# Overlapping the pair boundaries of a three-level feed-forward stage: transposes and one first layer issued inside the preceding pair's last level

## The chip, the cores and the metric

The kernel runs on one core of one Trainium2 chip. TensorE does the matrix products and the transposes, VectorE (DVE), ScalarE (ACT) and GpSimd (POOL) the elementwise work, SyncE (SP) issues DMAs. Each engine works through its own list of instructions in order; engines meet at semaphores only. The metric is the device time of one execution in microseconds.

## The reference, cut to what matters

The input is 8 sequences of 512 tokens with 128 features. Four blocks follow each other, each added to its input: attention, a gated feed-forward block, a block of linear attention with a three-level feed-forward, and a mixture of experts. The change is in the feed-forward of the third block and the start of the fourth:

```python
x = x + _linear_attn_with_memory(layernorm(x, ln1_g, ln1_b), wq, wk, wv, wo)
h = layernorm(x, ln2_g, ln2_b)
for l in range(LEVELS):                      # LEVELS = 3
    h = gelu(h @ cms_w1[l] + cms_b1[l]) @ cms_w2[l] + cms_b2[l]    # 128 -> 512 -> 128
return x + h
...
# fourth block, on its own layer norm of x: router first
logits = _gelu(xf @ router_w1 + router_b1) @ router_w2 + router_b2
topk_p, topk_i = jax.lax.top_k(softmax(logits), 2)
```

## The kernel before, in words

A sequence is four tiles of 128 tokens. The stage of the change ("third stage", prefix `c3`) takes the 8 sequences in four pairs, b = 0, 2, 4, 6, with k = 0, 1 for the two sequences of a pair. All its semaphores (`c3_*`) count upwards over the whole stage.

For a pair, each engine has a list written out by hand:

- GpSimd, `c3(b)`: the layer norm of both sequences (two operations each, lines 551 and 553), written to `d_xn[:, k]`; then, once ScalarE has evacuated the transposes, the low half of the split operand `hTr[:, k, 1]` (line 702, semaphore `c3_h`); then four additions into `X` (lines 705 and 708). The norm of a sequence waits only for the transposes of the sequence before it (`c3_tr`), so GpSimd does the next pair's norms as soon as it is through with the additions of this pair.
- TensorE, `c3_turn(b)`: four transposes for each k into bank k of PSUM. Then for each level `c3_first(b, lev, 0)`, `c3_first(b, lev, 1)`, `c3_second(b, lev, 0)`, `c3_second(b, lev, 1)`. A `c3_first` is 12 products of 512 columns into banks 2 to 5 (line 1931); for level 0 it waits for `c3_h`, and each of its four chunks waits until ScalarE has read the bank it writes (`c3_g`). A `c3_second` is 16 products of 512 columns (line 1940), or in the last level 32 products of 128 columns (line 1946), into bank 6 + k; it waits for all of its Gelu outputs that it reads.
- ScalarE, `c3_turned(b)`: two evacuations for each k (lines 1503, 1504), which wait for the transposes and for the `c3_first` that last reads `hTr[:, k, 0]` (`c3_w1`). Then four Gelus for each level and k (line 1512).
- VectorE, `c3_next(b, lev, k)`: two operations that make the operand of the next level (lines 1130, 1132); after the last level `c3_out(b, k)`: the addition into `X` and the statistics of the tokens.

The pair b = 4 (`routing`) also carries the router of the first four sequences: VectorE's `half_scale(0)` (a reciprocal, line 1037, after ScalarE's square root `half_root(0)`, line 1518, which needs two loads of activation tables, one before and one after it), the norms `r_norm(0)` to `r_norm(3)` (four tile operations each, line 1043), TensorE's `r_turn` and `r_hidden`, ScalarE's `r_evacuate` and `r_gelu`, and GpSimd's `moved(0)`: four subtractions (line 646), each waiting for one `r_norm`, and four additions (line 648); it stands in GpSimd's list between the norms and the low halves of the pair b = 6. The pair b = 6 (`sorting`) holds the routing decisions and `sort(0)` on VectorE; its end releases the first scatters of GpSimd (line 662). After the stage come the second half's router, its sort, and the experts.

Of the kernel before, what the change touches and what calls it, by code (L numbers as in the profile page):

```python
# [11 lines left out]
ACT = mybir.ActivationFunctionType  # L12
# [4 lines left out]
NSEQ = 8  # L17
# [3 lines left out]
LEVELS = 3  # L21
# [58 lines left out]


HSEQ = NSEQ // 2
RANK_BANK = (0, 7)
ROUTED_0, ROUTED = 5, 5 + 5 * (NSEQ // 2)
HT = NT // 2
# [121 lines left out]
def need(eng, sem, value):  # L207

    if not isinstance(value, int) or value > 0:
        eng.wait_ge(sem, value)  # L210
# [36 lines left out]
def build(nc, x, early, late, experts, seconds, out):  # L247
    with ExitStack() as ctx:
        S = {n: ctx.enter_context(nc.semaphore(n)) for n in SEMAPHORES}
# [4 lines left out]
        PS = ctx.enter_context(nc.psum_tensor("PS", [P, 8, 512], F32))  # L254
# [36 lines left out]
        def we(name):  # L291
            a, z = EARLY_AT[name]
            return WE[:, a:z]
# [5 lines left out]
        ident = we("ident")  # L299
# [483 lines left out]
        def _(dve):  # L783
# [255 lines left out]
            def r_norm(t):  # L1039
                dve.wait_ge(S["ln_rs"], 13 + t // HSEQ)  # L1040
                for j in range(TILES):
                    n = TILES * t + j
                    last = dve.tensor_scalar(xnb[t][:, j], X[:, n], MV[:, 0, n, 0:1], RS[:, 0, n:n + 1],
                                             ALU.subtract, ALU.mult)
                last.then_inc(S["r_xn"], 1)
# [82 lines left out]
            def c3_next(b, lev, k):  # L1128
                dve.wait_ge(S["c3_w2"], 3 * b + 2 * lev + k + 1)
                dve.tensor_scalar(hTr[:, k, 0], PS[:, 6 + k, :], we("cb2")[:, lev:lev + 1], None, ALU.add).then_inc(S["c3_uhi"], 1)  # L1130
                dve.wait_ge(S["c3_uhi"], 2 * b + 2 * lev + k + 1)
                dve.scalar_tensor_tensor(hTr[:, k, 1], PS[:, 6 + k, :], we("cb2")[:, lev:lev + 1],
                                         hTr[:, k, 0].bitcast(F32), ALU.add, ALU.subtract).then_inc(S["c3_w2e"], 1)
# [15 lines left out]
            for b in range(0, NSEQ, 2):  # L1149
                routing, sorting = b == HSEQ, b == NSEQ - 2  # L1150
                if sorting:
                    routes_0()
                    hots(0)
                for lev in range(LEVELS - 1):
                    if routing and lev == 0:
                        half_scale(0)
                    if routing:
                        r_norm(2 * lev)
                    c3_next(b, lev, 0)
                    c3_next(b, lev, 1)  # L1160
                    if routing:
                        r_norm(2 * lev + 1)
                    if sorting and lev == 0:
                        sort(0)
                c3_out(b, 0)
                c3_out(b, 1)
                if b == HSEQ - 2:
                    half_variance(0)
# [161 lines left out]
        def _(act):  # L1330
# [163 lines left out]
            act.wait_ge(S["w_late"], 16)  # L1494
            act.activation(swc, wl("shw"), ACT.Tanh, scale=0.5).then_inc(S["k_sw"], 1)

            def c3_turned(b):
                for k in (0, 1):
                    t = b + k
                    act.wait_ge(S["c3_tr"], t + 1)  # L1500
                    need(act, S["c3_h"], t - 1)
                    need(act, S["c3_w1"], 12 * b - 4 + 4 * k)
                    act.activation(hTr[:, k, 0], PS[:, k, :], ACT.Identity, scale=we("ln2_g"), bias=we("ln2_b"))
                    act.activation(d_hT[:, k], PS[:, k, :], ACT.Identity, scale=we("ln2_g"), bias=we("ln2_b"))\
                        .then_inc(S["c3_hT"], 1)

            def c3_gelu(b, lev, k):
                need(act, S["c3_w2"], 3 * b + 2 * lev + k - 1)
                for c in range(HC):
                    act.wait_ge(S["c3_w1"], 12 * b + 8 * lev + 4 * k + c + 1)  # L1510
                    bias = we("cb1")[:, 4 * lev + c:4 * lev + c + 1]
                    act.activation(d_G[:, k, SEQ * c:SEQ * (c + 1)], PS[:, 2 + c, :], ACT.Gelu_apprx_tanh, bias=bias)\  # L1512
                        .then_inc(S["c3_g"], 1)

            def half_root(h):
                part = slice(HT * h, HT * (h + 1))
                act.wait_ge(S["ln_var"], 12 + h)
                act.activation(SD[:, part], v1[:, part], ACT.Sqrt).then_inc(S["ln_sd"], 1)
# [9 lines left out]
                act.activation(HS[:, t], PS[:, t if t < HSEQ else 2 + t % 2, :], ACT.Gelu, bias=wl("gb")).then_inc(S["r_g"], 1)  # L1528

            for b in range(0, NSEQ, 2):  # L1530
                c3_turned(b)
                if b == HSEQ:
                    half_root(0)
                for lev in range(LEVELS):
                    for k in (0, 1):
                        if b == HSEQ and lev == LEVELS - 1:
                            r_evacuate(2 * k, k)
                            r_evacuate(2 * k + 1, k)
                        c3_gelu(b, lev, k)
                if b == HSEQ:  # L1540
                    for t in range(HSEQ):
                        r_gelu(t)
# [98 lines left out]
        def _(pe):  # L1641
            def turn(bank, src, k, eye):

                for j in range(TILES):
                    last = pe.transpose(PS[:, bank, P * j:P * (j + 1)], src[:, k, j], eye)
                return last
# [256 lines left out]
            pe.wait_ge(S["w_late"], 16)  # L1903
            eye = wl("lident")

            def c3_turn(b):
                for k in (0, 1):
                    t = b + k
                    pe.wait_ge(S["c3_xn"], t + 1)
                    need(pe, S["c3_hT"], t - 1)  # L1910
                    if b == NSEQ - 2:
                        pe.wait_ge(S["r_g"], k + 1)
                    turn(k, d_xn, k, ident).then_inc(S["c3_tr"], 1)

            def c3_first(b, lev, k):
                if lev == 0:
                    pe.wait_ge(S["c3_h"], b + k + 1)
                else:
                    pe.wait_ge(S["c3_w2e"], 3 * b + 2 * (lev - 1) + k + 1)
                if b + lev + k == 0:  # L1920
                    pe.wait_ge(S["c1_xp"], NSEQ)
                for c in range(HC):
                    need(pe, S["c3_g"], 12 * b + 8 * lev + 4 * k + c - 3)
                    if b == NSEQ - 2 and lev + k == 0:
                        if c < 2:
                            pe.wait_ge(S["r_g"], c + 3)
                        if c == 3:
                            pe.wait_ge(S["r_v"], 1)
                    at = 512 * lev + P * c
                    for n, (pw, px) in enumerate(PASSES):  # L1930
                        last = pe.matmul(PS[:, 2 + c, :], CWr[:, pw, at:at + P], hTr[:, k, px], start=n == 0, stop=n == 2)  # L1931
                    last.then_inc(S["c3_w1"], 1)
# [18 lines left out]
            def r_turn(t):  # L1951
                pe.wait_ge(S["r_xn"], t + 1)
                need(pe, S["r_xT"], t - 1)
                turn_tiles(t % 2, xnb[t], eye).then_inc(S["r_tr"], 1)
# [22 lines left out]
            def r_ranks(h):  # L1977

                pe.wait_ge(S["so_oh"], h + 1)
                width, bank = (2 * HT + 1) * EXPERTS, RANK_BANK[h]  # L1980
                pe.matmul(PS[:, bank, 0:width], triB, oh[:, h].rearrange("p i e -> p (i e)"), start=True, stop=False)
                for i in range(2 * HT):
                    last = pe.matmul(PS[:, bank, EXPERTS * (i + 1):width].rearrange("p (i e) -> p i e", e=EXPERTS), onesB,
                                     oh[:, h, i:i + 1].to_broadcast([P, 2 * HT - i, EXPERTS]), start=False, stop=i == 2 * HT - 1)
                last.then_inc(S["so_pf"], 1)

            for b in range(0, NSEQ, 2):
                routing, sorting = b == HSEQ, b == NSEQ - 2
                c3_turn(b)
                if sorting:  # L1990
                    for t in range(HSEQ):
                        r_logits(t)
                for lev in range(LEVELS):
                    c3_first(b, lev, 0)
                    if routing and lev == 2:
                        r_turn(2)
                        r_turn(3)
                    c3_first(b, lev, 1)
                    if sorting and lev == 0:
                        r_ranks(0)  # L2000
                    c3_second(b, lev, 0)
                    if routing and lev == 2:
                        for t in range(HSEQ):
                            r_hidden(t)
                    c3_second(b, lev, 1)
                    if routing and lev == 1:
                        r_turn(0)
                        r_turn(1)
# [273 lines left out]
```

## Time and profile before

| what | value |
|---|---|
| median of 3 runs | 1011.79 us (1010.87 to 1013.54) |
| the profiled execution's own time | 1014.94 us |
| its span in the trace | 1013.1 us |
| TensorE's mean granted clock over the span | 0.915 of full speed |
| third stage in the trace | about 376 to 562 us |
| TensorE busy over the whole span | 78% |

The times of rows are microseconds from the start of the span of that one execution. A busy share says how full an engine is, and not whether the end waits for it; for that the order in time and the idle stretches with what ended them are read. The granted clock is given as a share of full speed: 1.00 is 2.4 GHz and 0.50 is 1.2 GHz; a value between is a mean over a stretch with both.

### The profile page before, as it was taken

To read this page: it belongs to the slowest core of one execution; us is meant where nothing else is said; L and a number is where in the kernel's file an instruction comes from. 1 tells how busy PE (TensorE), PEld (TensorE's weight loads), DVE (VectorE), ACT (ScalarE), POOL (GpSimd) and SP (SyncE) were. 2 spreads that over 40 slices of the span, in tenths; PEclk is the share of its full clock that TensorE was granted. 3 is DMA by queue.
4 is the path that set the end of the run, shared out by engine and by line. 5 is a ranking of instruction groups with operands and counts; after the bars stand their busy time and mean duration, and the time that the engine had idled before them with its cause. 6 is when DMAs were issued, how large, how long until landed. Compare 5 with 4: busy or idle time off the path is not lost. (4 is left out here: it accounts for less than half of the span.)

```text
span 1013.1 us, 13076 instructions
## 1 busy us (share of the span) xinstructions
PE 787.8 (78%) x3904; PEld 543.1 (54%) x3904; DVE 602.4 (59%) x1503; ACT 566.8 (56%) x1000; POOL 486.1 (48%) x436
## 2 busy tenths in 40 slices
PE   7799997587888869999999757766573778767577
PEld 4588886344444436766777535544432444444255
DVE  6622333558877881224334578779765788787555
ACT  5744455544554215544644248967673888788533
POOL 1311202336543674314335765437774777457750
PEclk9899999799999989999989768787796999999789
DMA  9940000000000000000001534565656675543124
GB/s 346 425 111 1 0 1 1 1 1 0 1 1 1 0 1 1 1 1 0 1 1 34 180 82 118 186 180 168 214 180 188 184 220 160 186 131 108 50 76 127
DMA packets 75921, 92.91 MB, mean 92 GB/s; under 512 B 24032, under 2 KB 61920, under 8 KB 73808
## 3 DMA queue, kind: packets, MB, share of 16 engines
q1 hardware_dynamic: 65248, 65.87, 20.4%
q0 software_dynamic: 10464, 25.66, 8.0%
q8 instruction: 32, 0.52, 0.2%
q10 hardware_dynamic: 144, 0.59, 0.2%
q14 instruction: 33, 0.27, 0.1%
HBM read 45.95 MB, written 46.13 MB: 91 GB/s over the span
## 5 line engine op out<-in xcount | busy, mean ns | idle before, releaser
L757 POOL DMA_INDIRECT KEEP<-moved,small x96 | 103.4, 1077 | 78.8 <-issue 49.2
L2055 PE MATMUL PS<-TEMP,KEEP 128*128 x320 | 115.0, 502 | 32.8 <-ACT TEMP L1568 32.1
L662 POOL DMA_INDIRECT slots<-KEEP,small x96 | 102.9, 1072 | 46.4 <-issue 27.1
L1568 ACT ACTIVATE TEMP<-PS 128x512 f32<-128x512 f32 (+2 forms) x92 | 51.7, 562 | 93.4 <-DVE TEMP L1189 92.8
L2055 PEld LDWEIGHTS PS<-TEMP,KEEP 128*128 128x128 f32 x320 | 66.4, 223 | 60.1 <-issue 44.9
L1512 ACT ACTIVATE KEEP<-PS,TEMP 128x512 f32<-128x512 f32 x96 | 64.5, 689 | 55.5 <-PE PS L1931 54.4
L608 POOL TENSOR_TENSOR KEEP<-KEEP 128x1024 f32<-128x1024 f32 x32 | 63.7, 2005 | 52.3 <-PE PS L1849 50.5
L1931 PE MATMUL PS<-TEMP_R 128*128 128x512 f32 x288 | 78.9, 433 | 8.0 <-POOL TEMP_R L702 8.0
L2075 PE MATMUL PS<-KEEP,TEMP 128*64 128x128 f32 x480 | 39.4, 304 | 55.5 <-ACT KEEP L1600 24.7
L1931 PEld LDWEIGHTS PS<-TEMP_R 128*128 128x128 f32 x288 | 58.9, 207 | 25.2 <-POOL TEMP_R L702 8.9
L2075 PEld LDWEIGHTS PS<-KEEP,TEMP 128*64 128x64 f32 x480 | 28.6, 149 | 76.2 <-ACT KEEP L1600 35.4
L1849 PE MATMUL PS<-KEEP,TEMP 128*128 128x512 f32 x128 | 61.0, 604 | 9.6 <-DVE TEMP L948 8.2
L2044 PE MATMUL PS<-WL,KEEP 128*128 128x257 f32 (+1 forms) x128 | 48.8, 520 | 21.3 <-ACT TEMP L1568 12.7
L1581 ACT ACTIVATE KEEP<-PS,TEMP 64x128 f32<-64x128 f32 x160 | 57.6, 360 | 5.7 <-PE PS L2075 4.0
L1130 DVE TENSOR_SCALAR TEMP_R<-PS,TEMP 128x512 fp32r<-128x512 f32 x16 | 12.0, 752 | 76.3 <-PE PS L1940 76.3
L1940 PE MATMUL PS<-KEEP,TEMP 128*128 128x512 f32 x128 | 56.3, 593 | 0.0
L1189 DVE COPY TEMP<-PS 128x256 f32<-128x256 f32 (+1 forms) x92 | 43.9, 477 | 17.9 <-PE PS L2055 10.4
L1287 DVE SCALAR_TENSOR_TENSOR KEEP<-KEEP,small 128x256 f32<-128x256 f32 (+1 forms) x64 | 26.6, 415 | 43.3 <-DMA KEEP<-moved,small 36.7
L1651 PE MATMUL PS<-WL,TEMP 128*128 128x128 f32 x256 | 43.4, 315 | 10.4 <-DMA TEMP<-slots 5.8
L948 DVE TENSOR_TENSOR TEMP<-PS,KEEP 128x1024 f32<-128x1024 f32 x32 | 38.9, 1217 | 13.8 <-PE PS L1849 13.1
L1651 PEld LDWEIGHTS PS<-WL,TEMP 128*128 128x128 f32 x256 | 34.8, 162 | 22.8 <-issue 19.8
L2044 PEld LDWEIGHTS PS<-WL,KEEP 128*128 128x128 f32 x128 | 27.2, 230 | 36.3 <-ACT TEMP L1568 16.6
(270 smaller groups left out, 1889.9 us busy)
## 6 DMA issues: line engine op xcount, KB each, us to landing
slots<-LX SPq DMA_DIRECT2D x14, 1024.0 KB, 25.3
moved<-LX SPq DMA_DIRECT2D x20, 512.0 KB, 3.8
TEMP<-slots SPq DMA_DIRECT2D x20, 512.0 KB, 4.0
TEMP<-experts SPq DMA_DIRECT2D x80, 64.5 KB
TEMP<-seconds SPq DMA_DIRECT2D x1, 3072.0 KB
TEMP<-early SPq DMA_DIRECT2D x1, 2765.0 KB, 12.1
TEMP<-experts SPq DMA_DIRECT2D x80, 32.5 KB
TEMP<-slots SPq DMA_DIRECT2D x10, 258.0 KB, 3.4
```

The source lines that it names most:

```text
L608: pool.tensor_tensor(o, kk, vv, ALU.mult).then_inc(S["c1_kv"], 1)
L662: pool.indirect_dma_start(dst, bass.IndirectOffsetOnAxis(ap=pos[:, h, 2 * m + k:2 * m + k + 1], axis=0), src, None).then_inc(SC[h], 16)
L757: pool.indirect_dma_start(G[:, n % 4, k, 0:w], None, src, bass.IndirectOffsetOnAxis(ap=pos[:, h, 2 * m + k:2 * m + k + 1], axis=0))\
L1512: act.activation(d_G[:, k, SEQ * c:SEQ * (c + 1)], PS[:, 2 + c, :], ACT.Gelu_apprx_tanh, bias=bias)\
L1581: last = act.activation(hT[half, e % 3, P * j:P * (j + 1)], PS[half, bank, P * j:P * (j + 1)], ACT.Gelu, bias=W1[half, e % 4, j, 0:1])
L1651: last = pe.transpose(PS[:, bank, P * j:P * (j + 1)], src[:, j], eye)
L1849: last = pe.matmul(PS[:, 4 + 2 * (c % 2) + h, :], we("tril"), kv[:, c % 2, SEQ * h:SEQ * (h + 1)], start=True, stop=True)
L1931: last = pe.matmul(PS[:, 2 + c, :], CWr[:, pw, at:at + P], hTr[:, k, px], start=n == 0, stop=n == 2)
L1940: last = pe.matmul(PS[:, 6 + k, :], w2[:, P * c:P * (c + 1)], d_G[:, k, SEQ * c:SEQ * (c + 1)], start=c == 0, stop=c == HC - 1)
L2044: last = pe.matmul(PS[:, bank + j, 0:n], HS[:, hs_slot(g), col:col + P], wl("sw2")[:, 0:n], start=True, stop=True)
L2055: last = pe.matmul(o, hT[:, e % 3, P * j:P * (j + 1)], EW2[:, 384 * (j % 2):][:, bass.ds(at[j], n)], start=True, stop=True)
L2075: last = pe.matmul(PS[side:side + EHID, bank, part], W1[:, e % 4, j, 1 + EHID * a:1 + EHID * (a + 1)], xTs[:, x % 2, a, part], start=a == ...
```

## The change

For the pairs b = 2 and b = 4 (`TURNED_EARLY`), the transposes and the first layer of sequence k = 0 no longer stand at the head of the pair. TensorE issues them inside level 2 of the pair before, in this order: `c3_first(b, 2, 0)`, `c3_turn(b+2, 0)`, `c3_first(b, 2, 1)`, `c3_turn(b+2, 1)`, `c3_second(b, 2, 0)`, `c3_first(b+2, 0, 0)`, `c3_second(b, 2, 1)`. The next pair then begins with `c3_first(b+2, 0, 1)`. ScalarE evacuates the early transposes of k right after the last level's Gelus of k. The pair b = 6 keeps its old head. ScalarE's square root of the first half moves from ahead of level 0 of the pair b = 4 to behind it. VectorE does the reciprocal and all four router norms after the two `c3_next` of level 0, instead of one norm ahead of and one behind the `c3_next` of each of the first two levels. No instruction is added or taken away, and no DMA is moved.

```diff
+TURNED_EARLY = (2, 4)
...
                 for lev in range(LEVELS - 1):
+                    c3_next(b, lev, 0)
+                    c3_next(b, lev, 1)
                     if routing and lev == 0:
                         half_scale(0)
-                    if routing:
-                        r_norm(2 * lev)
-                    c3_next(b, lev, 0)
-                    c3_next(b, lev, 1)
-                    if routing:
-                        r_norm(2 * lev + 1)
+                        for t in range(HSEQ):
+                            r_norm(t)
...
             for b in range(0, NSEQ, 2):
-                c3_turned(b)
-                if b == HSEQ:
-                    half_root(0)
+                if b not in TURNED_EARLY:
+                    c3_turned(b, 0)
+                    c3_turned(b, 1)
                 for lev in range(LEVELS):
                     for k in (0, 1):
...
                         c3_gelu(b, lev, k)
+                        if lev == LEVELS - 1 and b + 2 in TURNED_EARLY:
+                            c3_turned(b + 2, k)
+                    if b == HSEQ and lev == 0:
+                        half_root(0)
...
                 routing, sorting = b == HSEQ, b == NSEQ - 2
-                c3_turn(b)
+                early, ahead = b in TURNED_EARLY, b + 2 in TURNED_EARLY
+                if not early:
+                    c3_turn(b, 0)
+                    c3_turn(b, 1)
...
                 for lev in range(LEVELS):
-                    c3_first(b, lev, 0)
+                    if lev > 0 or not early:
+                        c3_first(b, lev, 0)
                     if routing and lev == 2:
                         r_turn(2)
                         r_turn(3)
+                    if lev == 2 and ahead:
+                        c3_turn(b + 2, 0)
                     c3_first(b, lev, 1)
                     if sorting and lev == 0:
                         r_ranks(0)
+                    if lev == 2 and ahead:
+                        c3_turn(b + 2, 1)
                     c3_second(b, lev, 0)
                     if routing and lev == 2:
                         for t in range(HSEQ):
                             r_hidden(t)
+                    if lev == 2 and ahead:
+                        c3_first(b + 2, 0, 0)
                     c3_second(b, lev, 1)
```

(`c3_turn` and `c3_turned` take the sequence k as an argument instead of looping over both; their bodies and waits are the same.)

## Rows read from the trace of the kernel before

**Rows 1.** The page of the profile, its sections 1, 2 and 4.

```profile
PE 787.8 (78%) x3904; PEld 543.1 (54%) x3904; DVE 602.4 (59%) x1503; ACT 566.8 (56%) x1000; POOL 486.1 (48%) x436
...
PEclk9899999799999989999989768787796999999789
...
ACT 6%; POOL 6%; issue 5%; DVE 5%; PE 3%; DMA 1%; POOLq 0%; ACTq 0%; DVEq 0%; SPq 0%
```

**Rows 2.** Timeline of TensorE, first pair's last level to the second pair: start, us, what, idle before.

```profile
406.95 6.15 PE L1931 MATMUL PS<-TEMP_R 128*128 128x512 f32 x24
412.94 7.31 PE L1946 MATMUL PS<-TEMP,KEEP 128*128 128x128 f32 x64
420.08 1.04 PE L1645 MATMUL PS<-TEMP,KEEP 128*128 128x128 f32 x8
423.39 7.41 PE L1931 MATMUL PS<-TEMP_R 128*128 128x512 f32 x24 [2.27 <-POOL TEMP_R L702]
430.63 7.03 PE L1940 MATMUL PS<-KEEP,TEMP 128*128 128x512 f32 x16
```

**Rows 3.** The same for the third pair's head and the router's first transposes.

```profile
462.68 1.04 PE L1645 MATMUL PS<-TEMP,KEEP 128*128 128x128 f32 x8
465.99 7.32 PE L1931 MATMUL PS<-TEMP_R 128*128 128x512 f32 x24 [2.27 <-POOL TEMP_R L702]
473.14 7.03 PE L1940 MATMUL PS<-KEEP,TEMP 128*128 128x512 f32 x16
...
492.47 1.04 PE L1651 MATMUL PS<-WL,LX 128*128 128x128 f32 x8
493.26 3.03 PE L1931 MATMUL PS<-TEMP_R 128*128 128x512 f32 x12
```

**Rows 4.** Windows: us, busy time (xinstructions) of each engine, TensorE's granted clock, DMA.

```profile
421.20:423.40 2.20, 0.01 (x1) 0.01 (x1) 1.13 (x8) 2.20 (x4) 1.09 (x1) 1.00 0.01 4
423.40:430.60 7.20, 7.20 (x24) 5.79 (x25) 0.00 (x0) 4.65 (x8) 6.73 (x6) 0.76 0.00 1
466.00:473.10 7.10, 7.10 (x24) 5.74 (x25) 3.45 (x5) 6.97 (x11) 6.63 (x6) 0.77 0.00 1
492.40:496.00 3.60, 3.60 (x21) 3.06 (x20) 2.53 (x6) 2.77 (x5) 0.69 (x1) 1.00 0.00 0
```

**Rows 5.** Timeline of ScalarE, both boundaries and the second level of the third pair.

```profile
408.31 5.52 ACT L1512 ACTIVATE KEEP<-PS,TEMP 128x512 f32<-128x512 f32 x8 [6.94 <-PE PS L1931]
...
466.12 1.28 ACT L1518 ACT_TABLE_LOAD   x1
...
469.01 5.02 ACT L1512 ACTIVATE KEEP<-PS,TEMP 128x512 f32<-128x512 f32 x8
480.97 5.52 ACT L1512 ACTIVATE KEEP<-PS,TEMP 128x512 f32<-128x512 f32 x8 [6.93 <-PE PS L1931]
```

**Rows 6.** Timeline of GpSimd: a norm, a low part, the router's subtraction, the first scatter.

```profile
390.52 1.04 POOL L553 TENSOR_TENSOR KEEP<-KEEP,RS 128x512 f32<-128x512 f32 x1
422.24 1.09 POOL L702 TENSOR_TENSOR TEMP_R<-KEEP,TEMP_R 128x512 fp32r<-128x512 f32 x1 [30.68 <-ACT KEEP L1504]
...
484.87 1.29 POOL L646 TENSOR_TENSOR KEEP<-LX,WL 128x512 f32<-128x512 f32 x1 [0.68 <-DVE LX L1043]
...
539.18 1.16 POOL L662 DMA_INDIRECT slots<-KEEP,small  x1 [17.42 <-DVE small L1126]
```

**Rows 7.** Timeline of VectorE: the router's norms and the third pair's second level.

```profile
467.67 0.25 DVE L1037 RECIPROCAL RS<-SD 128x16 f32<-128x16 f32 x1 [1.70 <-ACT SD L1518]
467.95 3.19 DVE L1043 TENSOR_SCALAR LX<-X,MV,RS 128x128 f32<-128x128 f32 x4
...
481.67 3.12 DVE L1043 TENSOR_SCALAR LX<-X,MV,RS 128x128 f32<-128x128 f32 x8
489.23 0.75 DVE L1130 TENSOR_SCALAR TEMP_R<-PS,TEMP 128x512 fp32r<-128x512 f32 x1 [4.45 <-PE PS L1940]
...
561.09 4.19 DVE L1043 TENSOR_SCALAR TEMP<-X,MV,RS 128x128 f32<-128x128 f32 x16
```

More of the change, by code:

```diff
@@ L1495, in _, with c3_turned @@
             act.activation(swc, wl("shw"), ACT.Tanh, scale=0.5).then_inc(S["k_sw"], 1)
[L1497 to L1505, printed above, removed]
+            def c3_turned(b, k):
+                t = b + k
+                act.wait_ge(S["c3_tr"], t + 1)
+                need(act, S["c3_h"], t - 1)
+                need(act, S["c3_w1"], 12 * b - 4 + 4 * k)
+                act.activation(hTr[:, k, 0], PS[:, k, :], ACT.Identity, scale=we("ln2_g"), bias=we("ln2_b"))
+                act.activation(d_hT[:, k], PS[:, k, :], ACT.Identity, scale=we("ln2_g"), bias=we("ln2_b"))\
+                    .then_inc(S["c3_hT"], 1)
             def c3_gelu(b, lev, k):
@@ L1904, in _, with c3_turn @@
             eye = wl("lident")
[L1906 to L1913, printed above, removed]
+            def c3_turn(b, k):
+                t = b + k
+                pe.wait_ge(S["c3_xn"], t + 1)
+                need(pe, S["c3_hT"], t - 1)
+                if b == NSEQ - 2:
+                    pe.wait_ge(S["r_g"], k + 1)
+                turn(k, d_xn, k, ident).then_inc(S["c3_tr"], 1)
             def c3_first(b, lev, k):
```

## The prediction

> **What bounds the kernel now.** I read the page first. No engine is full, TensorE has the most with 78%, and the chain that ended last holds TensorE with 3% only [rows 1]. But the shares of that chain add up to 26 or so of 100: it is followed back only to about 754 us, so it says nothing of the third stage, which must be read in its own order of time. That I did with TensorE's timeline from 400 to 560 us. Inside a pair its groups stand end to end: 24 products of a first layer start at 406.95 and the last level's 64 at 412.94, the transposes at 420.08 [rows 2]. So within a pair TensorE is the bound. At the head of the next pair it stands still: the transposes end, and the first layer begins only at 423.39, after 2.27 us idle that GpSimd's low half (L702) ended [rows 2]. The same 2.27 stand ahead of the third pair [rows 3]. The reader is to see a serial handover there: transposes, evacuation on ScalarE, low half on GpSimd from 422.24 for 1.09 [rows 6], first product.
>
> Then the windows: the granted clock is 1.00 in the idle 421.2 to 423.4, but 0.76 in the 7.2 us behind it, and 0.77 in the same place of the third pair [rows 4]. So each handover costs twice, once as idle time and once as TensorE half-clocked (1.2 instead of 2.4 GHz) for part of the next first layer.
>
> Does the stage's end set the kernel's? The first scatter on GpSimd starts at 539.18 after 17.42 us of waiting for VectorE's sort [rows 6]; the sort waits for what TensorE makes in the fourth pair. The scatters, the experts and the way back hang on it and on the second half's sort. Nothing there starts at a fixed time. I read a shift of the stage as a shift of the end.
>
> **The change part by part.**
>
> *The handover, second pair.* From the transposes' start to the first `c3_second` of the pair takes 430.63 - 420.08 = 10.55 us [rows 2]. What work is in it? 24 first-layer products at full clock take 412.94 - 406.95 = 5.99 start to start [rows 2]; eight transposes take 493.26 - 492.47 = 0.79, from the router's own eight [rows 3]. Together 6.78. The change keeps this work and lets it stand gapless, so it saves 10.55 - 6.78 = 3.77.
>
> *Third pair.* 473.14 - 462.68 = 10.46 [rows 3], less the same 6.78: 3.68. Sum 7.45. About 5.0 of it is idle time, with the handover's pipeline tail, and 2.4 is clock: the first layer there takes 430.63 - 423.39 = 7.24 and 473.14 - 465.99 = 7.15 [rows 2, 3] against 5.99.
>
> *Is the new order really gapless?* I lay it out from 406.95 with half groups of 3.0 (first), 0.4 (four transposes), 3.57 (last level's second: (420.08 - 412.94) / 2, [rows 2]). `c3_first(0,2,0)` to 409.95; transposes of k = 0 to 410.35 (GpSimd's norms of both sequences were through at 391.56, [rows 6]); `c3_first(0,2,1)` to 413.35; transposes to 413.75; `c3_second(0,2,0)` to 417.31; the early first layer to 420.31; `c3_second(0,2,1)` to 423.88; `c3_first(2,0,1)` to 426.9. ScalarE's eight Gelus start at 408.31 and run 5.52 together [rows 5], so k = 0 is through at 411.1; the two inserted evacuations (0.78 each, overlapping, about 1.35) end at 412.4, and the low half on GpSimd at about 413.7. The early first layer needs it at 417.3: 3.6 us to spare. The Gelus of k = 1 move back by 1.35, to 415.2, and TensorE needs them at 417.3 (the bank's next writer) and 420.3. The evacuations of k = 1 end at 416.5, its low half at 417.8, needed at 423.9. All in hand. GpSimd's four additions now lie beside VectorE's `c3_out`, whose first result is next needed at 426.9, some 9 us later. GpSimd itself is idle 30.68 ahead of its low half [rows 6], so being started earlier costs it nothing.
>
> *ScalarE's square root.* Its two table loads and the root held the first Gelu of the third pair to 469.01, from 466.12 on [rows 5]: 2.9 us, which TensorE did not feel (10.46 against 10.55 without it). Now they stand behind level 0, where ScalarE is idle 6.93 ahead of the next Gelus [rows 5]. Zero; were the cover gone, it is at most 2.9.
>
> *The router's norms.* This part can turn into a loss. All sixteen tile operations and the reciprocal now have to fit on VectorE between the two `c3_next` of level 0 and that of level 1: from 481.67 to 489.23, 7.6 us [rows 7]. Undisturbed, sixteen take 4.19; four beside GpSimd's additions took 3.19, and eight with one subtraction across them 3.12 instead of 2.1 [rows 7]. Each `r_norm` but the last releases one subtraction of 1.29 on GpSimd [rows 6]: if each blocks VectorE for its length, 4.19 + 0.25 (the reciprocal, [rows 7]) + 3 x 1.3 = 8.3, which is 0.8 late. At the rate of the worst four throughout it is 4 x 3.19 + 0.25 = 13.0, 5.4 late. Behind the norms waits `c3_next(4,1,0)`, two operations (about 1.5 us) done at 490.8, and for it TensorE's next first layer, which starts only at 493.26 [rows 3] behind `c3_second(4,1,1)` and two transposes: 2.5 us to spare. So the bounds are 0 and 5.4 - 2.5 = 2.9 lost; nothing excludes a small gain, since `moved(0)` ends sooner, but nothing waits for that. I take 0, because the row nearest to the new place (eight with a subtraction) gives 8.3 or less.
>
> The Trainium skill, "SBUF — State Buffer", section "SBUF: two separate sides", speaks against this move: VectorE and GpSimd share a port pair as an exclusive lock held for a whole instruction, so the loser stops instead of slowing. The trace agrees in the 3.19 for four norms [rows 7]. By the lock the block takes the 8.3 already worked out, late by 0.8, and the sum stays at 7.45.
>
> *Everything else.* No DMA is moved. On SP only the waits come true earlier. The fourth pair's head is unchanged, and its low halves stand behind `moved(0)` on GpSimd, which can only end sooner: the last two norms stood behind the `c3_next` of level 0 and of level 1, and all four now end ahead of the latter.
>
> **Sum.** 3.77 + 3.68 - 0 - 0 = 7.45. Against the profiled execution's own 1014.94 that is 1007.5. The median of the runs is 1011.79, 3.15 below that execution; so 1004.4.
>
> **The rivals.**
>
> *Only the idle time goes.* The clock drops all the same, since the transposes, the short products of the last level and the switches stand where dense products stood. For it: it is 0.76 right behind transposes [rows 4]. Against it: that is behind transposes and a pause; it is 1.00 where eight router transposes stand between dense groups without a pause [rows 4]. Gain 7.45 - 2.4 = 5.0: 1006.8. The Trainium skill, "TensorE: Matmul & The Clock Gate", "Part 4: PE-mode transpose", says that transposes don't count as busy for the clock; by that rule this rival would hold wherever transposes alone lower activity enough, at 1006.8, but the row at 492.4 shows no drop. The same case holds late norms: 7.45 - 2.9 = 4.6 gained, 1007.2.
>
> *The shift is swallowed.* Something behind the stage (a DMA's landing, GpSimd's row of scatters) sets its own time. For it: the chain's visible part has waits, scatters and gathers in it and little TensorE [rows 1]. Against it: the first scatter itself waited 17.42 for the sort [rows 6]. Gain 0 to 3: 1008.8 to 1011.8, mostly counted as no change.
>
> *Slower: the clock behind the stage falls otherwise.* TensorE's clock behind 560 us is at 6 to 8 tenths for most slices [rows 1], and every pause there can land elsewhere once all is earlier. TensorE holds 3% of the span in the visible chain, 30 us [rows 1]. If its mean clock there fell from about 0.85 to 0.5, 30 us would become 51, 21 lost, 13.5 net: 1025. It decides from a mean of 0.63 on (30 x (0.85 / 0.63 - 1) = 10.5, three more than the gain). Against it: three runs with free phases lie within 2.7 us.
>
> *The change doesn't do what it says:* an early operand arrives late. The smallest reserve in the layout is 2.1 to 3.6 us at each boundary, so I give it no chance of its own.
>
> **How the numbers follow.** Forecast 0.72; only part gained (clock or norms) 0.13; swallowed 0.09; slower 0.06. A measurement of this kernel can tell about 0.3%, 3 us, from no change. The first two count as faster: 0.85; same 0.09; slower 0.06. The range: downwards the 7.45 plus the 2.7 us by which runs differ, 1001.7; upwards over the second case (1007.2) and the upper part of the swallowed one, 1009.6. Both tails outside hold about 0.15.
>
> **What the profile of the changed kernel would show.** Right: no idle time of TensorE ended by L702 in the second and third pair (only that of the first pair is left), a granted clock of 1.00 from the second pair's head on, about 6.0 for each group of 24 first-layer products; transposes L1645 in two groups of four within the last level; the first scatter near 531.7. `c3_next(4,1,0)` at most 1 us behind its product. Wrong: a wait of TensorE's on VectorE L1132 in the third pair's level 2, a clock below 0.9 at the two boundaries, or a first scatter that is 7 us earlier and an end that is not.

## The result and the profile after

Over 20 runs of each, the changed kernel takes 1010.04 us in the median (1004.33 to 1016.34) and the kernel before 1014.15 (1010.1 to 1020.36): ratio 0.9953, 95% interval 0.9936 to 0.9969. So it is faster, by 4.8 us (0.0047 x 1014) with an interval of 3.1 to 6.5. Forecast were 7.45 of gain and 1004.4 us, with 1009.6 as the upper end of the range. The three runs that the forecast started from had a median of 1011.79, 2.4 under that of the 20.

The page after, in the same lines as [rows 1]:

```profile
PE 788.1 (78%) x3904; PEld 541.1 (54%) x3904; DVE 602.1 (60%) x1503; ACT 565.4 (56%) x1000; POOL 485.9 (48%) x436
...
PEclk9899999799999988999999778878797999999688
...
ACT 6%; POOL 5%; issue 5%; DVE 5%; PE 4%; DMA 1%; POOLq 0%; ACTq 0%; DVEq 0%; SPq 0%
```

The page hardly shows the change. The span is 1008.7 instead of 1013.1. TensorE's timeline shows it, against [rows 2]:

```profile
408.93 3.36 PE L1932 MATMUL PS<-TEMP_R 128*128 128x512 f32 x12
412.12 0.60 PE L1647 MATMUL PS<-TEMP,KEEP 128*128 128x128 f32 x4
412.48 3.03 PE L1932 MATMUL PS<-TEMP_R 128*128 128x512 f32 x12
415.35 0.60 PE L1647 MATMUL PS<-TEMP,KEEP 128*128 128x128 f32 x4
415.79 3.74 PE L1947 MATMUL PS<-TEMP,KEEP 128*128 128x128 f32 x32
419.28 3.03 PE L1932 MATMUL PS<-TEMP_R 128*128 128x512 f32 x12
422.14 3.73 PE L1947 MATMUL PS<-TEMP,KEEP 128*128 128x128 f32 x32
425.63 3.03 PE L1932 MATMUL PS<-TEMP_R 128*128 128x512 f32 x12
428.50 7.03 PE L1941 MATMUL PS<-KEEP,TEMP 128*128 128x512 f32 x16
```

The reader is to see that no row has idle time before it. A row's start is the end of the work before it, and the order is that of the layout in the prediction. From the last level's first product to the next pair's first `c3_second` (I call this stretch a handover) it is 428.50 - 408.93 = 19.57 us; in [rows 2] it was 430.63 - 406.95 = 23.68. The third pair, against [rows 3]:

```profile
447.43 3.36 PE L1932 MATMUL PS<-TEMP_R 128*128 128x512 f32 x12
...
467.00 7.03 PE L1941 MATMUL PS<-KEEP,TEMP 128*128 128x512 f32 x16
473.46 3.35 PE L1932 MATMUL PS<-TEMP_R 128*128 128x512 f32 x12
477.21 3.04 PE L1932 MATMUL PS<-TEMP_R 128*128 128x512 f32 x12 [0.39 <-ACT KEEP L1510]
480.08 7.03 PE L1941 MATMUL PS<-KEEP,TEMP 128*128 128x512 f32 x16
```

The second handover is 467.00 - 447.43 = 19.57 against 23.59 by [rows 3] and the first level-2 product there at 449.55. But one level on there is a wait that the kernel before did not have: 0.39, ended by ScalarE's Gelu. What ScalarE does there:

```profile
467.90 1.28 ACT L1516 ACT_TABLE_LOAD   x1
469.20 0.22 ACT L1516 ACTIVATE SD<-small 128x16 f32<-128x16 f32 x1
475.08 1.28 ACT L1510 ACT_TABLE_LOAD   x1 [5.67 <-PE PS L1932]
476.38 4.73 ACT L1510 ACTIVATE KEEP<-PS,TEMP 128x512 f32<-128x512 f32 x8
```

The first table load of the root runs early, at 467.90. The second, back to the Gelu's tables, starts only at 475.08, when the next Gelu's input is there, and so stands on TensorE's path. And the norms on VectorE, against [rows 7]:

```profile
475.52 0.24 DVE L1038 RECIPROCAL RS<-SD 128x16 f32<-128x16 f32 x1
475.80 7.12 DVE L1044 TENSOR_SCALAR LX<-X,MV,RS 128x128 f32<-128x128 f32 x16
483.72 0.75 DVE L1131 TENSOR_SCALAR TEMP_R<-PS,TEMP 128x512 fp32r<-128x512 f32 x1 [0.81 <-PE PS L1941]
```

They take 7.12 for sixteen. Thirteen of them take 0.33 to 0.35 each; three take 1.30 to 1.32, each beside one of GpSimd's subtractions of 1.31 to 1.33. The `c3_next` behind them starts after 0.81 idle: it is not late.

The first scatter on GpSimd, 539.18 in [rows 6], now starts at 532.02, so this execution is 7.16 earlier there; its span ends only 4.4 earlier. That is what the prediction had named as a sign of being wrong ("a first scatter that is 7 us earlier and an end that is not"), and e1, e2, e11 and e12 look into it. That 532.02 is so near to the forecast 531.7 is luck: the stage itself, from its first product, is 8.4 shorter in these two traces, and it began 1.25 later. The clock, against [rows 4]:

```profile
409.00:430.00 21.00, 21.00 (x126) 17.88 (x125) 5.39 (x20) 13.07 (x20) 10.94 (x10) 1.00 0.01 2
467.00:480.00 13.00, 12.61 (x41) 7.44 (x40) 7.36 (x15) 7.28 (x12) 2.33 (x2) 1.00 0.00 1
509.00:516.00 7.00, 7.00 (x27) 5.63 (x27) 5.17 (x52) 5.28 (x8) 6.65 (x6) 0.76 0.00 1
```

It is 1.00 through both handovers, as forecast. It is 0.76 at the fourth pair's first layer, where the forecast had 1.00 and about 6.0 us for the layer; the layer takes 7.2.

### The profile page after: what moved, and what is told of

Same layout as the page of the kernel before. It is cut to its first block and busy times, and to the rows that moved or that the text cites. A ratio compares the mean times of both kernels' runs of the same rounds, so it can differ in the third digit from the quotient of the medians.

```text
span 1008.7 us, 13076 instructions
## 1 busy us (share of the span) xinstructions
PE 788.1 (78%) x3904; PEld 541.1 (54%) x3904; DVE 602.1 (60%) x1503; ACT 565.4 (56%) x1000; POOL 485.9 (48%) x436
## 5 line engine op out<-in xcount | busy, mean ns | idle before, releaser
L2066 PE MATMUL PS<-TEMP,KEEP 128*128 x320 | 111.9, 490 | 31.6 <-ACT TEMP L1570 30.9
L2066 PEld LDWEIGHTS PS<-TEMP,KEEP 128*128 128x128 f32 x320 | 64.0, 215 | 58.2 <-issue 44.0
L1932 PEld LDWEIGHTS PS<-TEMP_R 128*128 128x128 f32 x288 | 56.3, 199 | 20.1 <-issue 4.1
```

The source lines that it names most:

```text
L2066: last = pe.matmul(o, hT[:, e % 3, P * j:P * (j + 1)], EW2[:, 384 * (j % 2):][:, bass.ds(at[j], n)], start=True, stop=True)
```

## The experiments

The unaltered kernels were run again beside the altered ones, because one trace turned out to be one draw. "Handovers" below are read as above; "stage" is from the stage's first product (L1931 of the kernel before) to the first scatter; "last stage" is from SP's first load of the tokens at the end to the last instruction. Ratios are to the kernel before in the same job.

**e1, the changed kernel again.** No edit.

> The changed kernel unaltered, for a second trace of it. Theory A (the stage's gain passes to the end, and what differs between runs is TensorE's granted clock in the stretches around it): about 7 us faster than before in the mean, ratio 0.993; from the first product of the third stage to the first scatter again near 150 us (158.1 before); the first stretch of the stage and the last 40 us of the kernel come out up to 2 us different from the first trace of this same kernel. Theory B (part of the gain is lost behind the stage): ratio 0.995 to 0.996, and the stretch from the first scatter to the end again 2 to 3 us longer than the 473.9 of before.

Ratio 0.9932 (0.9907 to 0.9956). Handovers 19.61 and 19.59, stage 150.4 (149.7 in the first trace), last stage 34.2 (34.7). The ratio and the stage are those of theory A. But from the first scatter to the end it is 477.4, 3.5 longer than the 473.9, as theory B had it, so one of its two signs is there too.

**e2, the kernel before again.** No edit.

> The kernel before unaltered, for a second trace. Both theories: ratio 1.000. Theory A: the stretch from the first scatter to the end is not a constant of this kernel and differs from the 473.9 us of its first trace by 1 to 4 us, with half-clocked stretches in other places. Theory B: it stays within 1 us of 473.9, and the changed kernel's 476.7 stands apart.

Ratio 0.9991 (0.9968 to 1.0015). Its span is 1008.8, 4.3 less than in the trace that I predicted from. Stage 153.9 instead of 158.1. This is TensorE's timeline and the windows behind the two pauses:

```profile
408.63 6.15 PE L1931 MATMUL PS<-TEMP_R 128*128 128x512 f32 x24
...
425.07 5.85 PE L1931 MATMUL PS<-TEMP_R 128*128 128x512 f32 x24 [2.27 <-POOL TEMP_R L702]
430.76 7.03 PE L1940 MATMUL PS<-KEEP,TEMP 128*128 128x512 f32 x16
...
449.68 6.15 PE L1931 MATMUL PS<-TEMP_R 128*128 128x512 f32 x24
...
466.12 3.05 PE L1931 MATMUL PS<-TEMP_R 128*128 128x512 f32 x12 [2.27 <-POOL TEMP_R L702]
469.91 3.02 PE L1931 MATMUL PS<-TEMP_R 128*128 128x512 f32 x12 [0.74 <-ACT KEEP L1512]
472.77 7.03 PE L1940 MATMUL PS<-KEEP,TEMP 128*128 128x512 f32 x16
```

```profile
421.00:429.00 8.00, 5.73 (x34) 4.82 (x33) 1.95 (x9) 5.55 (x9) 4.68 (x5) 1.00 0.01 3
463.00:471.00 8.00, 4.99 (x25) 3.77 (x24) 6.01 (x15) 7.49 (x11) 5.63 (x5) 1.00 0.00 0
```

The pauses are the same 2.27, but the clock stays at 1.00 behind both. The first handover takes 430.76 - 408.63 = 22.13, not 23.68. The second takes 472.77 - 449.68 = 23.09: here a wait of 0.74 on ScalarE's Gelu shows up, held back by the root and its tables. At half clock TensorE was too slow to run into that wait. So "which TensorE did not feel" was true of the trace read, where both pauses were followed by half clock. As to the two theories, the stretch from the first scatter to the end is 472.8 here, 1.1 from the 473.9, which leaves the matter to the later runs.

**e3, one pair early.**

```diff
-TURNED_EARLY = (2, 4)
+TURNED_EARLY = (2,)
```

> Only the pair b = 2 is begun early; the pair b = 4 has its old head, the root and the norms stay where the change put them. Theory A: half of the stage's gain, 3.8 to 4.1 us, ratio 0.996, a pause of 2.27 us and a half-clocked first layer left at the third pair's head. Theory B: 2 to 3 us, ratio 0.9975.

Ratio 0.9982 (0.9964 to 1.0001). Handovers 19.58 and 23.68, the second with pause and half clock:

```profile
462.02 7.41 PE L1932 MATMUL PS<-TEMP_R 128*128 128x512 f32 x24 [2.27 <-POOL TEMP_R L703]
```

The ratio gives 1.8 us, with an interval of -0.1 to 3.7. From the handovers of e2, 22.13 - 19.58 = 2.55 less the 0.6 that the tables cost (see e6) is 1.9 us; where the clock holds at the second handover, the moved root adds up to 0.95 (see e4), which makes 2.9. The interval can't tell these apart. My 3.8 to 4.1 counted the clock as always lost.

**e4, only root and norms moved.**

```diff
-TURNED_EARLY = (2, 4)
+TURNED_EARLY = ()
```

> No pair is begun early; only the root and the norms stand where the change put them. Expected by both: nothing at the end, ratio 1.000, with 0.3 to 0.7 us lost at level 1 of the third pair, where a load of tables on ScalarE ends TensorE's wait. A rival that the norms themselves cost the missing 2 to 3 us would give 1.002 to 1.003 and a wait of TensorE's on VectorE.

Ratio 0.9984 (0.9958 to 1.0010). Handovers 22.14 and 22.14: the root's 0.95 is gone from the second, and both pauses of 2.27 are followed by full clock. The second:

```profile
465.95 5.86 PE L1932 MATMUL PS<-TEMP_R 128*128 128x512 f32 x24 [2.27 <-POOL TEMP_R L703]
```

Level 0 to level 1 of the third pair takes 13.07 instead of 12.45. TensorE waits 0.39 for ScalarE there, and nowhere in that pair for VectorE; the norms cost nothing.

**e5, only the early turns; root and norms as before.**

```diff
             for b in range(0, NSEQ, 2):
...
+                if b == HSEQ:
+                    half_root(0)
                 for lev in range(LEVELS):
...
-                    if b == HSEQ and lev == 0:
-                        half_root(0)
```

(and VectorE's four norms in their old places)

> Both pairs are begun early, but the root stays ahead of level 0 of the third pair and the norms stay one ahead of and one behind each c3_next. Expected: the first handover (last level's start to the next pair's first c3_second) 19.6 us as in the changed kernel. At the second, ScalarE waits in the root for VectorE's variance, then loads tables twice, so the first Gelu of the third pair comes 4 to 5 us late and TensorE waits for it: 22 to 24 us instead of 19.6, half of the whole gain gone; ratio 0.996. A rival, that the move of root and norms was not needed, gives 19.6 and 0.993.

Ratio 1.0009 (0.9987 to 1.0031): the gain is gone. Handovers 19.61 and 26.27; I had expected 22 to 24 for the second. ScalarE, then TensorE:

```profile
457.13 1.28 ACT L1518 ACT_TABLE_LOAD   x1
467.53 0.22 ACT L1518 ACTIVATE SD<-small 128x16 f32<-128x16 f32 x1 [9.12 <-DVE small L1033]
467.76 1.28 ACT L1512 ACT_TABLE_LOAD   x1
```

```profile
461.27 3.73 PE L1949 MATMUL PS<-TEMP,KEEP 128*128 128x128 f32 x32
469.89 4.58 PE L1934 MATMUL PS<-TEMP_R 128*128 128x512 f32 x12 [4.89 <-ACT KEEP L1512]
```

The root waits 9.12 for VectorE's variance, which needs the end of the pair before. The early layer's Gelus are queued behind it and TensorE waits 4.89; then its twelve products take 4.4 from start to start instead of 2.9, with a granted clock of 0.61. The norms stand behind the end of the handover and can't be its cause. So the move of the root is what makes the second early handover pay; it is worth 26.27 - 19.6 = 6.7 us there.

**e6, tables loaded right behind the root.**

```diff
                         half_root(0)
+                        act.preload_act_table_set("gelu_apprx_tanh_and_others")
```

> The changed kernel, with the Gelu's tables loaded right behind the root instead of when the next Gelu's input is there. Expected: level 0 to level 1 of the third pair takes 12.45 us again instead of 13.07 to 13.09, without a wait of TensorE's of 0.39; 0.6 us better than the changed kernel, too little for the ratio (0.993 to 0.994). If the norms on VectorE made that 0.6, it stays at 13.1.

Ratio 0.9936 (0.9909 to 0.9963), like the changed kernel's within the noise. In the trace:

```profile
468.94 7.03 PE L1942 MATMUL PS<-KEEP,TEMP 128*128 128x512 f32 x16
475.40 6.15 PE L1933 MATMUL PS<-TEMP_R 128*128 128x512 f32 x24
481.39 7.03 PE L1942 MATMUL PS<-KEEP,TEMP 128*128 128x512 f32 x16
```

481.39 - 468.94 = 12.45, and the wait is gone. The 0.6 was the place of the table load.

**e7 and e9, the pauses filled in the kernel before,** with products that nobody reads: five in e7, two in e9.

```diff
                 c3_turn(b)
+                if b in (2, 4):
+                    for _ in range(5):
+                        pe.matmul(PS[:, 5, :], we("cw2")[:, 0:P], d_G[:, 1, 0:SEQ], start=True, stop=True)
```

> The kernel before, with five products of 512 columns whose result nobody reads in each of the two pauses, so that TensorE waits for less than 0.3 us but the handover stays serial. This separates the clock from the pause. If the pause is what lets the clock fall: both handovers take 22.1 to 22.2 us (the two traces of the kernel before showed 23.68, 23.59, 22.13, 23.09), no half-clocked stretch behind them, and the mean gains 1 to 2 us, ratio 0.998 to 0.999. If the clock falls there for another reason (the short products of the last level), 23.6 stays possible and the ratio is 1.000.

e7: ratio 1.0047 (1.0016 to 1.0078), handovers 23.88 and 24.30. I had sized it wrongly: a product in f32 shows as two rows of 0.43, so five run 3.9 us and over the pause:

```profile
421.59 4.46 PE L1992 MATMUL PS<-KEEP,TEMP 128*128 128x512 f32 x10
425.48 6.14 PE L1931 MATMUL PS<-TEMP_R 128*128 128x512 f32 x24
```

(By the same reading the 16 rows of L1940 are the eight products of both sequences: one `c3_second` is 4 products of 512 columns, or 16 of 128 columns in the last level, and not the 16 and 32 that the description of the kernel gives.) So it tells of a delay: 1.75 at the first handover and 1.21 at the second against those of e2, 3.0 in all, and 4.8 (1.6 to 7.9) at the end: what is lost in the stage is lost at the end too.

> The kernel before with the two pauses filled by two products of 512 columns instead of five: four records of 0.43 in the trace, since each product in f32 shows as two, so about 1.7 of the 2.3 us. The five before took 3.9 us and ran over the pause. Expected: both handovers at 22.1 to 22.2 us, no half-clocked stretch behind them, the root's table loads perhaps 0.4 at the second; the mean gains about 1.5 us over the kernel before, ratio 0.997 to 1.000. If a handover of 23 us or more appears with full clock asked for by the filling, the pause is not what lets the clock fall.

e9: ratio 1.0016 (0.9989 to 1.0042), handovers 22.13 and 23.09 with the clock at 1.00:

```profile
425.23 5.86 PE L1931 MATMUL PS<-TEMP_R 128*128 128x512 f32 x24 [0.55 <-POOL TEMP_R L702]
...
466.28 3.06 PE L1931 MATMUL PS<-TEMP_R 128*128 128x512 f32 x12 [0.55 <-POOL TEMP_R L702]
470.08 3.02 PE L1931 MATMUL PS<-TEMP_R 128*128 128x512 f32 x12 [0.73 <-ACT KEEP L1512]
```

The waits are 0.55 instead of 2.27. But two unfilled traces show the same 22.13 and 23.09, so this one draw does not show that the filling held the clock. Over all traces the clock fell behind three of nine unfilled pauses of 2.27 and behind none of the four filled ones of e7 and e9; that is too few to tell. All nine stand behind eight transposes, so the runs don't part the pause from the transposes ahead of it either. What lets the clock fall stays open. The ratio does show that filling alone gains 1.1 us at most (0.9989), where I had expected about 1.5. If the filling does hold the clock, the clock's share of the two pauses is no more than that in the mean, against the 2.4 of the prediction.

**e8 and e10, two other pauses filled, on top of e6:** behind the stage's first transposes, and ahead of the fifth transposes of the last stage, where TensorE waits for VectorE and VectorE for the tokens' DMA. e8 with 4 and 8 products, e10 with 3 and 4.

```diff
                     c3_turn(b, 1)
+                if b == 0:
+                    for _ in range(3):
+                        pe.matmul(PS[:, 7, :], we("cw2")[:, 0:P], we("cw2")[:, 0:SEQ], start=True, stop=True)
...
+            for _ in range(4):
+                pe.matmul(PS[:, 3, :], wl("fw1")[:, 0:P], xTs[:, 1, 0], start=True, stop=True)
             f_turn(4)
```

> The kernel of e6, with products whose result nobody reads in two more pauses: four of 512 columns behind the transposes of the first pair, eight ahead of the fifth transposes of the last stage, where TensorE waits 4.5 to 4.9 us for a DMA. Expected: the first pair's first layer 6.0 to 6.7 us instead of 7.0 to 8.3; the last stage about 30 to 31 us instead of 31.8 to 34.7, every product of 512 columns there at 0.43 to 0.47 us; in sum 3 us better than the changed kernel, ratio 0.990. If the clock is not what makes the last stage differ between traces, it stays above 31.8.

e8: ratio 0.9950 (0.9930 to 0.9970). The first layer takes 5.99, but starts at 384.1; in the last stage the filling runs 7.0 us, over the DMA's arrival, and the stage takes 32.1. The ratio is that of e6 within the noise: what the clock gave, the overrun took for the most part.

> The kernel of e8 with three products instead of four at the stage's head and four instead of eight in the last stage, so that they fit in the pauses. Expected: first layer of the first pair 6.0 to 6.7 us, begun no later than 382.5 us; last stage 29.5 to 31 us and full clock; 2 to 3 us better than the changed kernel, ratio 0.990 to 0.992. If filling gives nothing net, the ratio stays at 0.993 to 0.995.

e10: ratio 0.9888 (0.9852 to 0.9923), median 1003.65 from 6 runs, against 1008.84 from 12 for the changed kernel in the same job. It is the fastest version here.

```profile
378.01 5.11 PE L1997 MATMUL PS<-TEMP 128*128 128x512 f32 x6
382.35 6.34 PE L1933 MATMUL PS<-TEMP_R 128*128 128x512 f32 x24
...
973.89 3.60 PE L2169 MATMUL PS<-KEEP,WL 128*128 128x512 f32 x8
978.54 0.63 PE L1654 MATMUL PS<-WL,KEEP 128*128 128x128 f32 x4 [1.06 <-DVE KEEP L1289]
979.95 3.67 PE L2142 MATMUL PS<-KEEP,WL 128*128 128x512 f32 x4 [0.78 <-ACT KEEP L1625]
...
984.98 1.98 PE L2142 MATMUL PS<-KEEP,WL 128*128 128x512 f32 x4 [0.91 <-ACT KEEP L1625]
```

The head starts at 382.35 as before and its first layer takes 388.54 - 382.35 = 6.19 instead of 7.7 to 8.3. The last stage takes 31.6, with one group of four rows still at 3.67 instead of 1.98; I had expected 29.5 to 31. The ratio's gain is larger than expected: the medians of this job differ by 5.2 us, where I had 2 to 3. The stage takes 146.5 against 149.7 in e11, and the last stage 31.6 against 32.6, 4.2 in all. But by the same reading (146.5 and 31.6 against 147.4 and 32.1) e10 should beat e8 by 1.4 us, and the ratios differ by 6; with six runs of e10, how much of its 5.2 will last is open.

**e11 and e12, both kernels a third time.** No edit.

> The changed kernel unaltered, third trace and ratio. If the gain is the stage's and passes to the end: ratio 0.993 to 0.995, both handovers at 19.6 us once more, and the last stage anywhere between 31.8 and 34.8 us. If the change itself lengthens the last stage, it is above 34 again.

Ratio 0.9950 (0.9930 to 0.9969). Handovers 19.58 and 19.57, stage 149.7, last stage 32.6: the long last stage is no constant of the change. From the first scatter to the end it is 473.0.

> The kernel before unaltered, third trace. Expected: ratio 1.000; each of the two handovers between 22.1 and 23.7 us, depending on where in it the clock falls; the last stage between 31.8 and 34.8. If the handovers are 22.1 both, the clock's part of the gain is small in the mean.

Ratio 1.0006 (0.9982 to 1.0029). Handovers 22.13 and 23.08 again, stage 153.9, last stage 31.8; from the first scatter to the end 472.8.

## Why the prediction was wrong, point by point

- **The bound, and that a shift passes on: right, as far as the ratios tell.** The stage is 5.4 us shorter in the mean of three traces each (155.3 to 149.9), and the three ratios give 4.8, 6.9 and 5.1 us at the end; e7's loss came through too. Single traces can't show it: the stretch from the first scatter to the last stage lies anywhere from 439.7 to 447.6 in the fourteen traces (before 442.1, 440.9, 440.9; after 442.0, 443.2, 440.4), and what makes it differ was not followed up. The 2.8 us by which the two first traces differ from the first scatter to the end lie in the last stage, where one more group of products ran at the lower clock:

```profile
981.47 3.78 PE L2138 MATMUL PS<-KEEP,WL 128*128 128x512 f32 x4 [0.78 <-ACT KEEP L1624]
985.04 1.06 PE L1653 MATMUL PS<-WL,KEEP 128*128 128x128 f32 x4
986.88 3.78 PE L2138 MATMUL PS<-KEEP,WL 128*128 128x512 f32 x4 [0.78 <-ACT KEEP L1624]
```

  The second of the two groups of four took 1.98 in the trace of before. The overrun kernel e7, which has the old order, shows the same pair of 3.78 and a last stage of 34.9, and e11 has 32.6. Which of these a kernel meets differs between executions; over three traces each, before has 31.8, 31.9, 31.8 and after 34.7, 34.2, 32.6. That the change's shift makes the long one likelier is possible and is not shown.
- **The layout of the new order: right.** 19.57 to 19.61 at both handovers in all six traces with early turns and the moved root, where 23.68 - 3.77 = 19.91 was worked out; each evacuation and low half was in time.
- **The clock's term, 2.4 us: this step failed.** That 2.4 of the 7.45 is clock was read from one execution (first layers of 7.24 and 7.15 against 5.99) and taken for a property of the pause. In the two other traces of the kernel before the clock stays at 1.00 behind the same pauses of 2.27, and the handovers are 22.13 and 23.09, so the term is 0 there. The same pause stands once in e3, with half clock behind it, and twice in e4, without: three losses at nine pauses. What decides it is open. That the clock stayed at 1.00 through the new handovers, in all six traces of them, came as forecast.
- **"Zero" for the root, "which TensorE did not feel": wrong in both directions.** At full clock the root ahead of level 0 costs 23.09 - 22.14 = 0.95 (e2 and e12 against e4), which the change gains. In its new place the second table load waits for the Gelu that needs it and costs 0.63 (13.08 against 12.45), shown by e6. And had it stayed in its old place, it would have cost 6.7 in the new order (e5), which the prediction doesn't mention: the part that it priced at nothing is what the second handover's gain hangs on.
- **The norms: right.** With the reciprocal they take 7.4 (475.52 to 482.92) against the 8.3 worked out with 1.3 for each of three subtractions; each cost 0.98. The rule of the Trainium skill ("SBUF — State Buffer", "SBUF: two separate sides") agrees in kind: three single operations take 1.30 to 1.32 instead of 0.34, and the others aren't slowed. TensorE waited for none of it.
- **The transposes' rule.** If transposes alone could let the clock fall (the rival that leaned on the Trainium skill, "TensorE: Matmul & The Clock Gate", "Part 4: PE-mode transpose"), it could have fallen in the new handovers. It did not: four transposes (0.4 us) between dense groups left it at 1.00, and no handover of 19.6 had a loss. Whether eight transposes and a pause together matter is not shown (see e9).
- **The sum with the measured terms.** Two of three executions of before: 22.13 + 23.09 - 2 x 19.57 = 6.08, less 0.63 = 5.45. At the fourth pair's first layer the changed kernel's three traces lose 1.2 to the clock (38.4 from the first `c3_second` of the third pair's level 1 to the fourth pair's first) where two of before lose none (37.2) and one loses 2.8 (40.0). This is no constant of the new order either: e6 and e10 lose nothing there (37.3), e8 loses 1.2. So the stage gains 4.2 (153.9 to 149.7) against those two traces, and 158.1 to 149.7 = 8.4 against the one that I had read; the 4.8 measured lies between, near the former.
- **The base.** 1004.4 rested on a median of three runs, and single runs of this kernel lie from 1010 to 1020. From 1014.15 the same 7.45 give 1006.7, still 3.3 under the measured 1010.04; the 5.45 from the traces give 1008.7, and the 4.2 of the whole stage 1009.9. So 2.4 of the miss of 5.6 us is the base and the rest the gain. The 2.7 us by which the three runs differed, on which the lower end and the 0.3% rest, were too small a measure of that.

The rivals: the one that only the idle time is gained comes nearest in size (5.0), but by luck, since the clock did not fall in the new handovers and mostly had not in the old. The swallowed gain and the slower one did not come.

## What to carry to other kernels

Take a stall's idle time from one trace, but not the slow clock behind it: look at the same place in several executions first, because the loss may be there in one of three. Where an engine runs at half clock, it hides waits of its own that appear at full clock; lay the path out at both. When work is pulled across a boundary, look for what stands ahead of its consumer on the other engines (here a square root that took back all of the gain in e5), and load activation tables explicitly where there is idle time, not where the next user waits.

## What the hardware showed that I had not expected

- Behind the same pause of 2.27 us of TensorE the granted clock was about 0.77 three times (both pauses of one execution of the kernel before, one of e3) and 1.00 six times.
- Executions of one kernel on one core spread by 10 us (1010.1 to 1020.36), while the pieces of the third stage that have no change of clock in them agree within 0.02 us between traces (18.92 or 18.93 from the second pair's first `c3_second` to its last level in all fourteen).
- A load of activation tables that is not asked for explicitly can come as late as its user's input: the Gelu's started at 475.08, after 5.67 us of idle time on ScalarE. It is not always so: the root's load in e5 ran at 457.13, and the root itself waited 9.12 behind it. What makes the difference was not tried.
- Three of the sixteen norm operations on VectorE ran beside a subtraction on GpSimd and took 1.30 to 1.32 us instead of 0.34; those between were not slowed.
